# First attention of a two-layer kernel: values of two groups projected together, written-out step orders, transposes alternating with weighing matmuls

## Chip, cores and metric

The kernel runs on one core of one Trainium2 chip. The metric is the device time of one execution in microseconds, as the median of several runs.

## The reference

Two transformer layers on 1024 tokens of width 256. Here only the first attention matters: 16 query heads in 4 groups of 4, each group with one key head and one value head of 128, a batch of 1 as the kernel gets it, and causal softmax.

```python
q = (x @ wq).reshape(b, t, 16, 128); k = (x @ wk).reshape(b, t, 4, 128); v = (x @ wv).reshape(b, t, 4, 128)
scores = einsum('bhqd,bhkd->bhqk', q, repeat(k, 4)) / sqrt(128)      # keys after the query: -inf
out = softmax(scores) @ repeat(v, 4)                                  # per head
return out.reshape(b, t, 2048) @ wo
```

Behind it come a feed-forward layer whose weights are looked up in a table of 16 values by index, a second attention with 16 heads of 16, and a mixture of experts with a shared expert.

## The kernel before

**Number format.** Every large product is made of three matmuls of float32r parts: large by large, large by small, small by large. So whatever leaves PSUM for another product takes two steps: ScalarE copies the large part (names ending in h), VectorE subtracts it from PSUM for the small part (names ending in l). TensorE reads 128 x 128 weights for every matmul; `mm` (L1195) issues one, `mm3` (L1198) three, and all of them carry L1196 in the profile.

**Tiles.** P is 128; there are TT = 8 token tiles of 128 and KT = 2 tiles of the width. PSUM has 8 banks of 512 float32 columns: 0 to 3 for scores and projections, 4 and 5 for transposes (T_BANK), 6 for weighed values (O_BANK), 7 for outputs (Y_BANK).

**A group.** The attention runs over groups g = 0 to 3, the first three in a hardware loop, the last written out. A group is a list of steps in one order (STEPS, L87 to L127), and each engine takes the steps that concern it in that order:

- S i h: scores of token tile i and its causal width (i+1) x 128, for 4, 2 or 1 heads at once (22 units a group). After the products of each head one matmul of `identb` by `maskb` adds the causal mask on the last 128 columns. Two units fit in banks 0 to 3, so a unit waits for the exponentials of the one two before (L1277). A width over 512 is split by `key_chunks` (L60) into 512 and the rest: tile 4 has 512 + 128 columns.
- M i h: VectorE's minimum of (negated) scores (L940). E i h: ScalarE's exponential with the row sum (L701).
- T u j: four transposes (L1314) of the probabilities of query tile u and key block j, one for each head, into bank 4 or 5; then ScalarE's pth (L715) and VectorE's ptl (L953). T u u+1 transposes instead the reciprocal row sums rsum, broadcast, which ScalarE copies as rbc (L720). The reciprocal itself (L949) stands on VectorE ahead of the first T of each u.
- V u j: three matmuls of 512 columns add value block j times those probabilities into bank 6 (L1326 to L1328). It waits for ptl. After V u u VectorE scales the sum (on, L962), GpSimd (POOL) splits it (oh L578, ol L580), and O u, 12 matmuls of 256 columns, projects it with wo (L1251); VectorE adds it to acc (L966).
- N c: a chunk of the group's values, four token tiles by 128 columns, 24 matmuls of 128 columns (L1229 to L1239). N 0 and N 1 stand behind S 1 0 and before the first T. P c: a chunk of the next group's keys (c 0, 1) or queries (c 2 to 9), 6 matmuls of 512 columns (L1241 to L1248), near the end of the list. S 0 0 waits for all ten (L1275).
- L n: one of 32 look-ups a group for the feed-forward weights on VectorE: a compare (hit, L890) and a multiply-add into w0 (L899), about one a score unit and twelve at the end of the list. In the last group the P steps become W steps, which split finished weights (w0h L681, w0l L926).

**Other queues.** GpSimd splits wo at the start of a group, the outputs of each token tile, and between token tiles 4 and 5 the whole next wq, wk, wv of a group (1536 columns, L561 and L563). SyncE issues the next group's weights, each when the split of the one before is done (L489 to L496).

## Time and profile before

| | us |
|---|---|
| median of 3 runs (lowest to highest) | 834.58 (834.52 to 836.31) |
| the profiled execution | 842.95 |
| its span, first to last instruction | 841.1 |
| TensorE busy | 743.5 |
| VectorE busy | 606.3 |
| ScalarE busy | 401.7 |
| GpSimd busy | 156.6 |

The profiled execution takes 1.9 us more than its span, and is 8.4 us above the median of the runs without a profile. In the rows, PE is TensorE's matmuls, PEld its weight loads, DVE VectorE, ACT ScalarE, POOL GpSimd, SPq SyncE's queue. Matmuls are pipelined: a row's duration overlaps the next one's, so the cost of a matmul in a stream is read from start to start. A timeline row is start, duration, engine, line, operation, output<-inputs, shapes, count. A row of windows is the window and its length, then busy time (and instructions) of PE, PEld, DVE, ACT and POOL, the granted clock of TensorE (1.00 is 2.4 GHz), the share of DMA and its GB/s.

### The profile page before, as it was taken

What the parts mean: (1) busy time and instruction counts of PE and PEld (TensorE: products, weight loads), DVE (VectorE), ACT (ScalarE), POOL (GpSimd) and SP (SyncE); (2) the same over time, 40 slices, a digit from 0 to 9 for tenths busy, and PEclk for the clock granted to TensorE, in tenths of its full rate; (3) what the DMA queues carried; (4) which work ended last, traced back from release to release, by engine and by line L of the source; (5) the groups of instructions that cost most, each with busy time, mean ns of one, the idle gap of its engine ahead of it and who ended that gap; (6) DMA issues with size and microseconds to landing.
All of it is one profiled execution on the core that took longest, in us unless ns stands there. A gap on an engine that the chain in (4) does not pass through costs nothing.

```text
span 841.1 us, 12833 instructions
## 1 busy us (share of the span) xinstructions
PE 743.5 (88%) x4560; PEld 536.8 (64%) x4564; DVE 606.3 (72%) x1104; ACT 401.7 (48%) x820; POOL 156.6 (19%) x114
## 2 busy tenths in 40 slices
PE   1889999989899799899899968996988889999997
PEld 1678777878678678677787756885753444343334
DVE  6458898678988598987688893557456778686703
ACT  1445554454454464553545632253543345656684
POOL 6012411222310231312131112607110000000000
PEclk9999999999999999999999987997997999999999
DMA  6000010000100100000000004300994000000001
GB/s 203 0 30 2 1 39 1 26 28 0 38 0 0 42 12 0 0 0 0 1 1 1 1 1 110 91 1 1 194 184 74 1 2 1 2 1 3 1 2 51
DMA packets 10725, 24.12 MB, mean 29 GB/s; under 512 B 1784, under 2 KB 3832, under 8 KB 10544
## 3 DMA queue, kind: packets, MB, share of 16 engines
q1 hardware_dynamic: 10208, 21.09, 10.2%
q0 software_dynamic: 464, 2.38, 1.5%
q8 instruction: 26, 0.43, 0.2%
q14 instruction: 27, 0.22, 0.1%
HBM read 21.56 MB, written 4.19 MB: 31 GB/s over the span
## 4 chain that ended last, share of the span: by engine, by line
PE 61%; DVE 21%; issue 9%; ACT 8%; DMA 1%; SPq 1%; DVEq 0%; ACTq 0%
PE ps L1196 53%; PE ps L1314 6%; DVE low L1073 4%; DVE ptl L953 3%; DVE w L899 3%; DVE nmin L940 3%; ACT pt L822 2%; DVE hit L890 2%; ACT pth L715 2%; ACT prob L701 1%; DVE on L962 1%; DVE ql L919 1%; PE ps L1211 1%; DVE w0l L926 1%; ACT xact L800 1%
## 5 line engine op out<-in xcount | busy, mean ns | idle before, releaser
L701 ACT ACTIVATE prob<-ps,nmin 128x128 f32<-128x128 f32 (+7 forms) x128 | 94.3, 741 | 90.4 <-DVE nmin L940 89.5
L953 DVE TENSOR_TENSOR ptl<-ps,pth 128x512 fp32r<-128x512 f32 x144 | 98.2, 682 | 31.7 <-ACT pth L715 30.5
L715 ACT ACTIVATE pth<-ps 128x512 fp32r<-128x512 f32 x144 | 84.8, 596 | 66.8 <-PE ps L1314 66.8
L899 DVE SCALAR_TENSOR_TENSOR w<-hit,lut_sb,w 128x576 bf16 (+1 forms) x128 | 115.0, 898 | 1.2 <-DVE hit L890 0.5
L1073 DVE TENSOR_REDUCE low<-ps 128x1 f32<-128x512 f32 (+3 forms) x192 | 95.0, 550 | 26.2 <-PE ps L1196 25.9
L822 ACT ACTIVATE pt<-ps 128x512 f32<-128x512 f32 (+3 forms) x192 | 85.6, 494 | 54.0 <-PE ps L1196 53.0
L578 POOL CAST oh<-on 128x512 fp32r<-128x512 f32 x32 | 36.9, 1152 | 378.6 <-DVE on L962 378.6
L940 DVE TENSOR_REDUCE nmin<-ps 128x1 f32<-128x640 f32 (+6 forms) x88 | 90.0, 1023 | 19.0 <-PE ps L1196 19.0
L1314 PE MATMUL ps<-ident,prob 128*128 128x128 f32 x576 | 89.4, 281 | 14.6 <-DVE ptl L953 13.0
L1314 PEld LDWEIGHTS ps<-ident,prob 128*128 128x128 f32 x576 | 66.2, 143 | 33.0 <-DVE ptl L953 22.2
L1196 PE MATMUL ps<-pth,vh 128*128 128x512 f32 x144 | 69.3, 481 | 5.9 <-DVE ptl L953 5.8
L1196 PE MATMUL ps<-ks,qs 96*128 96x512 bf16 (+3 forms) x192 | 59.8, 340 | 6.5 <-DVE low L1073 5.4
L1196 PE MATMUL ps<-kh,qh 128*128 128x512 f32 (+3 forms) x192 | 61.6, 375 | 3.5 <-DVE ql L919 3.5
L1196 PE MATMUL ps<-qs,ks 99*128 99x512 bf16 (+3 forms) x192 | 59.2, 333 | 3.8 <-DMA qs<-rows 1.5
L1196 PE MATMUL ps<-maskb,identb 128*128 128x128 bf16 x256 | 58.6, 232 | 0.0
L1196 PE MATMUL ps<-pth,vl 128*128 128x512 f32 x144 | 57.5, 399 | 0.0
L1196 PE MATMUL ps<-ptl,vh 128*128 128x512 f32 x144 | 57.1, 396 | 0.0
L1196 PE MATMUL ps<-kl,qh 128*128 128x512 f32 (+3 forms) x192 | 57.0, 351 | 0.0
L1196 PE MATMUL ps<-kh,ql 128*128 128x512 f32 (+3 forms) x192 | 56.8, 350 | 0.0
L890 DVE TENSOR_SCALAR hit<-idxb 128x576 bf16<-128x576 bf16 x128 | 50.8, 397 | 0.1
L1196 PEld LDWEIGHTS ps<-qs,ks 99*128 99x128 bf16 x192 | 18.1, 98 | 46.9 <-ACT pt L822 32.9
L580 POOL TENSOR_TENSOR ol<-on,oh 128x512 fp32r<-128x512 f32 x32 | 41.6, 1299 | 2.6
(221 smaller groups left out, 1627.9 us busy)
## 6 DMA issues: line engine op xcount, KB each, us to landing
wq_st<-wqkv SPq DMA_DIRECT2D x4, 768.0 KB, 4.3
qs<-scratch SPq DMA_DIRECT2D x24, 128.0 KB, 10.7
ks<-scratch SPq DMA_DIRECT2D x24, 128.0 KB, 12.7
idx_st<-idx SPq DMA_DIRECT2D x4, 576.0 KB, 3.7
wo_st<-wo SPq DMA_DIRECT2D x4, 512.0 KB, 3.3
acc<-x SPq DMA_DIRECT2D x8, 128.0 KB, 2.4
w_st<-w SPq DMA_DIRECT2D x1, 1024.0 KB, 10.6
out<-acc SPq DMA_DIRECT2D x4, 256.0 KB, 2.2
```

What stands on the lines that cost most here:

```text
L578: pool.tensor_copy(oh[:, u % 2, :], on[:]).then_inc(osplit, 1)
L580: pool.tensor_tensor(ol[:, u % 2, :], on[:], f32(oh[:, u % 2, :]), ALU.subtract).then_inc(osplit, 1)
L701: ins = act.activation(prob[:, i % 2, h, 0:causal_width(i)], unit_scores(i, h0)[:, k, :], ACT.Exp, scale=-1.0, bias=nmin[:, i % 2, h:h + 1 ...
L715: act.activation(pth[:, b % PT_RING, :], src, ACT.Copy).then_inc(tr_h, 1)
L822: act.activation(pt1[:, n % PT1_RING, 0:q1 - q0], ps[:, n % AHEAD, 0:q1 - q0], ACT.Exp, scale=-1.0).then_inc(b_e, 1)
L890: dve.tensor_scalar(hit[:, n % 2, :], idxb[:, cols], float(n // 2), None, ALU.is_equal).then_inc(s_piece, 1)
L899: dve.scalar_tensor_tensor(out=piece, in0=hit[:, half, :], scalar=lut_sb[:, j:j + 1], in1=piece, op0=ALU.mult, op1=ALU.add).then_inc(s_pie ...
L940: dve.tensor_reduce(nmin[:, i % 2, h:h + n], unit_scores(i, h), AX_X, ALU.min).then_inc(nm, 1)
L953: dve.tensor_tensor(ptl[:, b % PT_RING, :], ps[:, T_BANK + m % 2, :], f32(pth[:, b % PT_RING, :]), ALU.subtract).then_inc(tr_l, 1)
L1073: dve.tensor_reduce(dst, ps[:, bank:bank + -(-width // BANK), :].rearrange("p b n -> p (b n)")[:, 0:width], AX_X, ALU.min).then_inc(a_min, 1)
L1196: return pe.matmul(out_, l, r, start=first, stop=last, skip_group_check=True, **kw)
L1314: ins = pe.transpose(o, src, ident[:])
```

## The change

- The order of a group's steps is written out as text, one order for even groups and one for odd ones, and the loop over groups is unrolled. The reciprocal is a step of its own (R u).
- Values: in an even group, 4 chunks N project two token tiles each for this group and the next (256 columns, 12 matmuls); odd groups have none. Their weights have their own tiles, transfers and splits; vl lies in the space of xn, which is free then. All value chunks use Y_BANK.
- Scores of tile 4 are cut into 320 + 320 columns in two banks, and VectorE and ScalarE read both. One mask matmul serves all heads of a bank: 1 for tile 0, 2 for tile 1, where it was 4 each.
- On TensorE, where a T step stands right before a V step of another entry, they alternate: transpose, weighing matmul, transpose, weighing matmul, two transposes, weighing matmul.
- Waits: chunk 0 and 2 of the next group's projections wait for the exponentials that free their banks; S 0 0 waits for the ninth chunk and S 2 0 for the tenth; weights are split by GpSimd in five pieces, after the outputs of token tiles 1 to 5, and each projection waits for its piece.

```diff
+PAIR = 2
+VCHUNKS = TT // 2
+PROJECTIONS = 2 + 2 * HG
+EVEN = """
+M00 L S00
+E00 L R0 S10
+M10 N0 E10 E20 M20 M22 S20
+T01 T00 N1 R1 S22
+S30
+T10 E22 V00 N2 R2 T12 V10 T11 T20 M30 N3 M32 S32
+E30 T21 V11 E32 T23 O0 T22 M40 M41 S40
+S41
+T30 E40 V20 L V21 V22 R3 L T31 T32 E41 M42 M43 O1 E42 L L M50 E43 S42
+S43
+T34 T33 L V30 S50
+V31 V32 R4 T40 M51 S51
+V33 L T41 T42 O2 V40 E50 L E51 T43 S52
+M52 S53
+M53 V41 T45 T44 O3 V42 V43 E52 E53 L L T50 M60 S60
+V44 L T51 T52 E60 S61
+M61 R5 V50 T53 E61 V51 V52 S62
+L L L M62 M63 T54 L L S63
+E62 E63 T56 O4 V53 M70 T55 S70
+V54 T60 E70 S71
+M71 V55 T61 E71 L T62 S72
+M72 T63 V60 V61 L O5 T64 R6 L T65 M73 V62 S73
+V63 V64 V65 E72 L T67 L L T66 E73 P0 P1 T70 L V66 P2 R7 T71 T72 P3 P4 T73 V70 V71 T74 L
+V72 V73 T75 T76 O6 L L L L P5 T78 T77 V74 V75 L P6 V76 V77 L P7 P8 P9 O7 L
+"""
+ODD = """
+E00 S00
+M00 M10 L R0 S10
+S20
+L E10 R1 M20 T01 T00 E20 S22
+M22 T10 E22 V00 L R2 T12 S30
+V10 M30 T11 E30 M32 S32
+T20 T21 V11 E32 R3 S40
+T23 M40 T22 M41 O0 T30 S41
+V20 V21 T31 V22 E40 E41 L T32 O1 S42
+S43
+V30 V31 M42 E42 L M43 L T34 T33 S50
+L V32 E43 M50 T40 T41 V33 S51
+E50 E51 M51 L R4 T42 S52
+M52 T43 L O2 V40 E52 M53 V41 S53
+L T45 V42 T44 S60
+V43 L E53 T50 M60 T51 S61
+V44 M61 T52 R5 O3 V50 V51 E60 S62
+E61 V52 L L M62 T53 M63 E62 S63
+E63 L O4 T54 V53 L T56 L M70 S70
+T55 T60 E70 L S71
+V54 V55 T61 T62 M71 S72
+M72 L L E71 R6 V60 V61 E72 T63 T64 V62 M73 S73
+L O5 L E73 T65 T67 L V63 L P0 V64 T66 T70 L P1 P2 V65 V66 T71 T72 R7 P3 L L V70 P4
+T73 T74 V71 O6 L V72 V73 L L T75 T76 V74 P5 T78 L T77 P6 V75 V76 V77 P7 P8 L P9 O7 L
+"""
...
+def group_steps(g):
+    if g < G - 1:
+        return STEPS[g % PAIR]
+    kept = [st for st in STEPS[g % PAIR] if st[0] != "P" or st[1] in (0, 2, 4, 6)]
+    return [("W", st[1] // 2) if st[0] == "P" else st for st in kept]
...
-            return c % 4 if c < PQK else (O_BANK, Y_BANK)[c - PQK]
+            return c % 4 if c < PROJECTIONS else Y_BANK
...
+        def score_chunks(i):
+            w = causal_width(i)
+            return [(0, w // 2), (w // 2, w // 2)] if BANK < w < BANK + 2 * P else key_chunks(i)
...
-            sp.dma_start(wq_st[:], wqkv0[0]).then_inc(s_wq, 16)
+            sp.dma_start(wq_st[:], wqk0[0]).then_inc(s_wq, 16)
+            sp.dma_start(wv_st[:], wv0[0]).then_inc(s_wv, 16)
...
+                sp.wait_ge(s_wsplit, 2 * QK_PIECES * g)
+                sp.dma_start(wq_st[:], wqk0[g]).then_inc(s_wq, 16)
+                if g % PAIR == 1 and g < G - 1:
+                    sp.wait_ge(s_wvsplit, g + 1)
+                    sp.dma_start(wv_st[:], wv0[g // PAIR + 1]).then_inc(s_wv, 16)
...
+            def split_qk(g, piece):
+                head = (HG, *range(HG))[piece]
...
+                pool.tensor_copy(wq_h[:, :, w], wq_st[:, :, w]).then_inc(s_wsplit, 1)
...
+                pool.tensor_tensor(wq_l[:, :, w], wq_st[:, :, w], f32(wq_h[:, :, w]), ALU.subtract).then_inc(s_wsplit, 1)
...
+                    if g < G - 1 and 1 <= u <= QK_PIECES:
+                        split_qk(g + 1, u - 1)
+                    if g < G - 1 and g % PAIR == 1 and u == 0:
+                        split_wv(g // PAIR + 1)
...
+                    elif st[0] == "R":
+                        u = st[1]
+                        dve.wait_ge(ex, g * len(SCORES) + softmax_end(u))
+                        dve.reciprocal(rsum[:, u % 2, :], ssum[:, u % 2, :]).then_inc(rc, 1)
...
-                if c == 0:
-                    pe.wait_ge(s_wsplit, 2 * g + 2)
-                if c >= PQK:
-                    pe.wait_ge(ya, g * TT + 1)
-                elif c >= 4:
-                    pe.wait_ge(pj_l, g * PJ + c - 3)
                 bank = ps[:, projection_bank(c), :]
                 if chunk[0] == "v":
-                    first = True
-                    for a in range(4):
-                        tok = slice((chunk[1] * 4 + a) * P, (chunk[1] * 4 + a + 1) * P)
-                        o = bank[:, a * P:(a + 1) * P]
-                        w = slice((HG + 1) * P, (HG + 2) * P)
+                    pe.wait_ge(s_wvsplit, 2 * (g // PAIR) + 2)
+                    pe.wait_ge(*y_free(("N", chunk[1]), g))
+                    for a in range(2):
+                        t = 2 * chunk[1] + a
+                        tok = slice(t * P, (t + 1) * P)
+                        o = bank[:, a * PAIR * P:(a + 1) * PAIR * P]
                         for kt in range(KT):
-                            ins = mm(o, xh[:, kt, tok], wq_h[:, kt, w], first, False)
-                            first = False
-                            ins = mm(o, xh[:, kt, tok], wq_l[:, kt, w], False, False)
-                            ins = mm(o, xl[:, kt, tok], wq_h[:, kt, w], False, a == 3 and kt == KT - 1)
+                            ins = mm3(o, xh[:, kt, tok], xl[:, kt, tok], wv_h[:, kt, :], wv_l[:, kt, :],
+                                      a == 0 and kt == 0, a == 1 and kt == KT - 1)
                 else:
+                    if g > 0 and c in (0, 2):
+                        pe.wait_ge(ex, g * len(SCORES) - 1 + c // 2)
+                    if c >= 4:
+                        pe.wait_ge(pj_l, PROJECTION_NO[(g, c - 4)] + 1)
                     half = chunk[-1]
                     head = HG if chunk[0] == "k" else chunk[1]
+                    pe.wait_ge(s_wsplit, 2 * (g * QK_PIECES + (0 if chunk[0] == "k" else head + 1)) + 2)
                     w = slice(head * P, (head + 1) * P)
                     tok = slice(half * BANK, (half + 1) * BANK)
...
                 ins.then_inc(pj, 1)
...
+                pe.wait_ge(*y_free(("O", u), g))
+                pe.wait_ge(s_wosplit, 2 * g + 2)
...
+            def score_unit(g, i, h):
+                n = SCORE_NO[(i, h)]
+                if n in (0, 2):
+                    pe.wait_ge(pj_l, PROJECTION_NO[(g, PROJECTIONS - 2 + n // 2)] + 1)
+                if n >= 2:
+                    pe.wait_ge(ex, g * len(SCORES) + n - 1)
+                tok = slice(i * P, (i + 1) * P)
+                s, bank_heads, w = 2 * (n % 2), heads_in_bank(i), causal_width(i)
+                for k in range(heads_at_once(i)):
+                    for q, part in ((qh, kh), (qh, kl), (ql, kh)):
+                        for b, (k0, m) in enumerate(score_chunks(i)):
+                            at = k % bank_heads * score_stride(i)
+                            mm(ps[:, s + k // bank_heads + b, at:at + m], q[:, h + k, tok], part[:, k0:k0 + m],
+                               k % bank_heads == 0 and q is qh and part is kh, False)
+                    if k % bank_heads == bank_heads - 1:
+                        _, m = score_chunks(i)[-1]
+                        bank = s + k // bank_heads + len(score_chunks(i)) - 1
+                        o = ps[:, bank, 0:bank_heads * score_stride(i)] if bank_heads > 1 else ps[:, bank, 0:m]
+                        o = o.rearrange("p (h k) -> p h k", h=bank_heads)[:, :, m - P:m]
+                        masks = maskb[:].rearrange("p (h k) -> p h k", h=1).broadcast_to([P, bank_heads, P])
+                        ins = mm(o, identb[:], masks, False, True)
+                ins.then_inc(sc, 1)
+            def turn_block(g, key, weighed=None):
+                u, j = key
...
+                for h in range(HG):
+                    o = ps[:, T_BANK + n % 2, h * P:(h + 1) * P]
+                    if is_block(key):
+                        src = prob[:, u % 2, h, j * P:(j + 1) * P]
+                    else:
+                        src = rsum[:, u % 2, h:h + 1].broadcast_to([P, P])
+                    ins = pe.transpose(o, src, ident[:])
+                    if weighed is not None:
+                        if h == 0:
+                            weigh_waits(g, *weighed)
+                        if h < 2:
+                            weigh_part(g, *weighed, h)
+                ins.then_inc(tr, 1)
+                if weighed is not None:
+                    weigh_part(g, *weighed, 2)
...
+            def weigh_waits(g, u, j):
+                b = g * BLOCKS + BLOCK_NO[(u, j)]
+                pe.wait_ge(tr_l, b + 1)
+                if u == j and j % 2 == 0:
+                    pe.wait_ge(pj_l, PROJECTION_NO[(g - g % PAIR, PROJECTIONS + j // 2)] + 1)
+                if j == 0 and g * TT + u > 0:
+                    pe.wait_ge(onorm, g * TT + u)
+            def weigh_part(g, u, j, part):
+                b = g * BLOCKS + BLOCK_NO[(u, j)]
+                r, of = b % PT_RING, slice(g % PAIR * P, (g % PAIR + 1) * P)
+                v, pt = ((vh, pth), (vh, ptl), (vl, pth))[part]
+                ins = mm(ps[:, O_BANK, :], v[:, j, of], pt[:, r, :], j == 0 and part == 0, j == u and part == 2)
+                if part == 2:
+                    ins.then_inc(pvb, 1)
...
+            def group(g):
+                kept = [st for st in group_steps(g) if st[0] in "PNSTVO"]
+                beside = {k: kept[k + 1][1:] for k in range(len(kept) - 1)
+                          if kept[k][0] == "T" and kept[k + 1][0] == "V" and kept[k + 1][1:] != kept[k][1:]}
+                for k, st in enumerate(kept):
                     if st[0] == "P":
                         project(g + 1, st[1])
                     elif st[0] == "N":
-                        project(g, PQK + st[1])
+                        project(g, PROJECTIONS + st[1])
                     elif st[0] == "S":
...
+                        score_unit(g, st[1], st[2])
                     elif st[0] == "T":
...
+                        turn_block(g, st[1:], beside.get(k))
+                    elif st[0] == "V" and k - 1 not in beside:
+                        weigh_block(g, st[1], st[2])
```

## Rows read from the trace of the kernel before

**Rows 1.** The page: its first line and the busy time of each engine.

```profile
span 841.1 us, 12833 instructions
...
PE 743.5 (88%) x4560; PEld 536.8 (64%) x4564; DVE 606.3 (72%) x1104; ACT 401.7 (48%) x820; POOL 156.6 (19%) x114
```

**Rows 2.** Windows by group: x instructions, PEclk the granted clock (1.00 is 2.4 GHz).

```profile
41.00:163.00 122.00, 112.95 (x691) 93.23 (x691) 99.29 (x161) 58.95 (x122) 27.87 (x20) 0.99 0.04 13
163.00:284.00 121.00, 112.73 (x690) 92.87 (x690) 99.94 (x161) 60.10 (x132) 27.66 (x20) 0.99 0.06 20
284.00:405.00 121.00, 111.82 (x695) 92.28 (x694) 98.94 (x160) 58.38 (x127) 27.87 (x20) 1.00 0.02 5
405.00:506.00 101.00, 88.72 (x517) 70.93 (x517) 88.34 (x147) 49.87 (x97) 17.49 (x15) 0.95 0.00 1
```

**Rows 3.** Waits of TensorE, 41 to 506 us: us in total, times, longest us.

```profile
PE ps L1314 <- DVE ptl L953: 14.4, 27, 1.3
PE ps L1314 <- DVE rsum L949: 11.7, 8, 2.1
PE ps L1196 <- DVE ptl L953: 5.8, 13, 1.9
PE ps L1196 <- DVE ql L919: 3.5, 4, 1.4
...
PE ps L1314 <- ACT prob L701: 1.2, 4, 0.4
PE ps L1196 <- POOL ol L580: 1.0, 3, 0.3
```

**Rows 4.** Timeline of TensorE, values of group 0: first and last of 48 matmuls.

```profile
45.05 0.31 PE L1196 MATMUL ps<-wq_h,xh 128*128 128x128 f32 x1
...
50.33 0.27 PE L1196 MATMUL ps<-wq_h,xl 128*128 128x128 f32 x1
```

**Rows 5.** Timeline of TensorE, one output projection: first and last of 12.

```profile
340.49 0.28 PE L1196 MATMUL ps<-wo_h,oh 128*128 128x256 f32 x1
...
341.81 0.28 PE L1196 MATMUL ps<-wo_h,ol 128*128 128x256 f32 x1
```

**Rows 6.** Timeline of TensorE, scores of tile 4: 512 and 128 columns in turn.

```profile
306.56 0.51 PE L1196 MATMUL ps<-kl,qh 128*128 128x512 f32 x2
306.90 0.50 PE L1196 MATMUL ps<-kh,ql 128*128 128x512 f32 x2
```

**Rows 7.** Timeline of TensorE, scores of tile 2: 384 columns.

```profile
177.34 0.34 PE L1196 MATMUL ps<-kh,ql 128*128 128x384 f32 x1
177.52 0.23 PE L1196 MATMUL ps<-maskb,identb 128*128 128x128 bf16 x1
```

**Rows 8.** Timeline of TensorE: a mask, four transposes, three weighing matmuls.

```profile
348.80 0.23 PE L1196 MATMUL ps<-maskb,identb 128*128 128x128 bf16 x1
348.87 0.61 PE L1314 MATMUL ps<-ident,prob 128*128 128x128 f32 x4
349.23 0.48 PE L1196 MATMUL ps<-pth,vh 128*128 128x512 f32 x1
349.55 0.40 PE L1196 MATMUL ps<-ptl,vh 128*128 128x512 f32 x1
349.78 0.40 PE L1196 MATMUL ps<-pth,vl 128*128 128x512 f32 x1
```

**Rows 9.** Windows: the start of group 0.

```profile
51.00:54.00 3.00, 1.90 (x9) 1.90 (x10) 0.78 (x2) 0.83 (x2) 0.00 (x0) 0.66 0.00 0
54.00:57.00 3.00, 3.00 (x16) 2.16 (x14) 2.06 (x4) 1.16 (x2) 0.00 (x0) 0.77 0.01 3
```

**Rows 10.** Timeline of all engines: GpSimd beside VectorE.

```profile
338.60 3.49 POOL L563 TENSOR_TENSOR wq_l<-wq_st,wq_h 128x1536 fp32r<-128x1536 f32 x1
339.16 3.54 DVE L899 SCALAR_TENSOR_TENSOR w<-hit,lut_sb,w 128x576 bf16 x1
```

**Rows 11.** Windows: the end of the last group.

```profile
480.00:506.00 26.00, 18.65 (x94) 13.88 (x94) 23.56 (x39) 10.38 (x17) 2.95 (x3) 0.87 0.00 1
```

More of the change, by code:

```diff
@@ L1334, in _ @@
                 project(0, c)
-            with pe.Fori(0, G - 1) as g:
-                group(g, True)
-            group(G - 1, False)
+            for g in range(G):
+                group(g)
             def w0_tile(which, kt, it):
```

306 lines of the change are left out of this document (131 added, 175 removed).

## Prediction

> **What bounds the kernel now.** I read the page's first lines, then busy times by stage, then TensorE's waits in the first attention, then single stretches of its timeline. The span is 841.1 us and TensorE is busy for 743.5 of it, VectorE for 606.3 [rows 1]. By stage [rows 2], the three full groups of the first attention take 122, 121 and 121 us and the last, without projections behind it, 101 us. A full group keeps TensorE busy for 112 to 113 us and VectorE for 99 to 100. So TensorE is first in line, with VectorE 12 us behind it. That second number decides how much can be won.
>
> The waits of TensorE from 41 to 506 us, in the six lines of [rows 3], add up to 37.6 us. Of this 20.2 us is for the small parts of transposed probabilities (ptl, 14.4 and 5.8), 11.7 us for the reciprocal sums at the start of groups (rsum), 3.5 us for the last projected queries (ql), and 2.2 us for the rest. Each is a wait in the order of the work, not a missing engine: VectorE has 21 idle us in every full group [rows 2].
>
> **The change, part by part.** The sum is made against the profiled execution, 842.95 us; it is 8.4 us above the median of the three runs, 834.58. I subtract the same saving from either.
>
> Values. Before, each group projects values with 2 chunks of 24 matmuls, 128 columns wide: 192 in all. 47 spacings lie between the first and last start of the 48 of one group, 45.05 and 50.33 us, 0.112 each [rows 4]. After, an even group projects for two groups, 4 chunks of 12 matmuls, 256 wide: 96 in all. Width 256 is shown by the output projection: 11 spacings from 340.49 to 341.81 us, 0.120 each [rows 5]. So 192 x 0.112 = 21.5 becomes 96 x 0.120 = 11.5 us: minus 10.0. It falls in the odd groups (minus 5.4 each); an even one pays 0.4 more. Half the width costs nearly the same, so the weight load, not the columns, sets the spacing. The Trainium skill, "TensorE: Matmul & The Clock Gate", section Back-to-back issue gap, gives for a lone stream columns over 2.4 GHz plus 2.5 ns, an estimate of 56 ns for 128 and 109 ns for 256 columns, by which this part would bring nothing; the same section says that with a load before each matmul both set the spacing, and rows 4 side with that.
>
> Scores of token tile 4 (640 keys). Each product is 512 + 128 columns now: 306.56 to 306.90 us, 0.34 [rows 6]. After, it is 320 + 320. The nearest widths are 256 (0.120) and 384, whose spacing is 0.18 (177.34 to 177.52) [rows 7]; between them lies 0.15, so 0.30 a product. 3 products x 4 heads x 4 groups = 48 at minus 0.045: minus 2.2 us, with ends of minus 4.8 (at 0.12) and plus 1.0 (at 0.18). The minimum and the exponential read as many elements as before: nothing.
>
> Masks. For tiles 0 and 1 one matmul masks all heads of a bank: 8 masks of a group become 3. One mask costs 0.07 us (348.80 to 348.87) [rows 8]. A wide one can cost what 512 columns cost, 0.23 [rows 8], or 256 columns, 0.12 each. 8 x 0.07 = 0.56 against 0.23 + 0.24: minus 0.1 a group, minus 0.4 us in all.
>
> Alternation. A pair is alternated only where a transposing step stands right before a weighing one: 12 times in an even group, 10 in an odd one, 13 in the last, 47 in all. Before, four transposes in a row take 0.36 us to the next start, the first weighing 0.32, the others 0.23 [rows 8]. Four narrow ones and three wide ones are 1.14 us together. Does mixing hide weight loads? Rows 6 are the nearest test: there wide and narrow alternate already, and 512 + 128 columns still cost 0.34, which is 0.23 plus the 0.11 of a narrow one in a row of its own kind. A narrow matmul exposes the load behind it wherever it stands, so I take zero. Ends: minus 5 us if each of the two moved transposes hid half of its 0.11 (47 x 2 x 0.055), plus 5 if switching cost as much. It also adds a wait: the weighing's ptl now stands behind the first transpose, with the other three queued behind it, and ScalarE's copy (L715) waits for the fourth. That copy comes two weighings later, 0.5 us, 47 times; it matters only where ScalarE's copy is next on the path, and is in the upper end.
>
> Start of a group. Rsum is waited for because VectorE takes the two value chunks before the reciprocal; now R stands on its own right behind the exponentials, and values are put between scores and transposes. Odd groups have no values there: after S00 and S10 the scores S20 wait for the first exponentials, and I leave 0.7 us a group for that. Of 11.7 us I take 9. After the first of these waits in group 0 TensorE also ran slow: granted 0.66 and 0.77 in two windows of 3 us [rows 9], 1.7 us of clock lost in that start. I take 3 us back over the starts, ends 0 and 5.
>
> End of a group. S00 now waits for the ninth projected chunk instead of the tenth, and one chunk costs 1.4 us (6 x 0.23): of 3.5 us I take 3. The wait for POOL's ol, 1.0 us, shrinks by 0.5, as one more projection covers it.
>
> Middle. 20.2 us of ptl waits remain. In the last 26 us of the last group VectorE is busy 23.6 [rows 11]: the look-ups there (12 before, 13 now behind S73) and the W steps fill it, and no order of the rest helps. Some 6 us of the waits lie in that tail and stay. Of the other 14 I take 7: in the new order transposes go in twos with scores between them and their weighing, but up to three look-ups in a row now stand ahead of some minima (19 or 20 of the 32 lie before S73, as the 20 before). Ends: 0 and 14.
>
> GpSimd. wq_l now takes one instruction of 3.49 us in each of three groups, and a look-up of VectorE beside it took 3.54 instead of some 0.8 [rows 10]. Split into five pieces of about 3.49/6 = 0.6 us each, one collision costs at most 0.6. VectorE gains up to 2.7 us three times; the ptl wait of TensorE behind it is already in the middle part, so I add 1 us. POOL's queue is otherwise as short of work as before: each piece, under a microsecond, stands ahead of one split of outputs. The Trainium skill, "SBUF — State Buffer", section on ports, calls this an exclusive lock held for a whole instruction; rows 10 agree.
>
> Moved DMAs: the value weights are a fifth queue entry (two transfers of 256 KB), the first loaded at the start behind the queries' weights and split last, the second asked for in group 0 and needed in group 2, and SP's other entries wait for the same splits as before; nothing. The value chunks now share the output's bank (Y) and each waits until ScalarE and VectorE have emptied it: at least one score unit or transposing step of over a microsecond lies between any two, so nothing. The written-out groups drop the loop; its turns at 163 and 284 us show no wait of their own among rows 3, so nothing.
>
> Sum: 10.0 + 2.2 + 0.4 + 9 + 3 + 3 + 0.5 + 7 + 1 = 36. But the saving shortens TensorE's part, while VectorE keeps its 99 us: a full group would fall to about 112 us with VectorE at 0.89 of it. Where two engines are that close, part of a removed wait comes back behind another one. VectorE was busy 0.82 of a full group, and TensorE lost 9 us of 121; I give back 6 us. That leaves **minus 30 us**: 813 for a profiled execution, 805 for the median.
>
> **Rivals.** (a) VectorE becomes the bound: odd groups, with 112 us of TensorE work less 6, end on VectorE's chain of minimum, exponential, copy, subtraction. For it: 99 us busy and the clusters of look-ups. Against it: 21 idle us a group. Then only the matmul savings, 12.6, and a few us of starts count: minus 8 to minus 18, 817 to 827. (b) More than forecast: the middle waits go altogether, nothing is given back, mixing hides loads. Minus 42 to minus 55, 780 to 793. (c) Slower: TensorE's clock falls inside groups. Waits of 1.5 to 2 us next to a row of transposes preceded the low clock at the starts [rows 3, 9], and the tail of the last group ran at a mean of 0.87 [rows 11]. The new order puts transposes in twos and leaves odd groups without the matmuls of the value projection between the first scores and the first transposes. At the low level the same work takes twice as long; if 80 of the 465 us ran at it, 40 us would be lost, more than the 30 gained: 845. It decides from 60 us at the low level on, a mean clock of 0.93 in the attention where 0.99 is shown [rows 2]. Against it: rows 2 grant 0.99 and 1.00 over full groups with all their waits and transposes. The Trainium skill, "TensorE: Matmul & The Clock Gate", section PE-mode transpose, says that transposes don't count as busy time in the way that matmuls do; by it longer rows of transposes would fall slow and alternated ones would not. (d) The change does not do what it says, since its 47 alternated pairs save nothing; that is in the forecast already.
>
> **How the numbers follow.** Forecast (minus 18 to minus 42) 0.62; (a) 0.19; (b) 0.09; (c) in a mild form that eats most of the gain or more, 0.10, of which slower by over 0.2% (about what a measurement tells from no change) 0.07 and the same 0.02. Faster 0.91, same 0.02, slower 0.07. The range takes the forecast, nearly all of (a) and the near end of (b): 790 to 825.
>
> **What would show it.** Right: 96 value matmuls about 0.12 us apart; scores of 320 columns 0.15 apart; 1.14 us for an alternated pair; rsum waits under 3 us in all, ql under 1; full groups of 110 to 114 us with VectorE near 0.89. Wrong: an alternated pair far from 1.14 us; a granted clock under 0.95 in the groups; VectorE at 0.95; ptl waits above 20 us.

## The result, and the profile after

The changed kernel takes 793.53 us, median of 4 runs (791.06 to 796.00), beside 835.44 us for the kernel before on the same chip: a ratio of 0.9497, 95% interval 0.9459 to 0.9534. The forecast was 805 (790 to 825), a saving of 30 us; measured were 42. Here and below, ratios and intervals are of fast executions alone: one that takes over 1.5% more than the fastest of its kernel is left out, which concerns one execution each in experiments 9 and 10 and three of six in experiment 11. The profiled execution took 796.0 us, 47 less than the 842.95 of before (span against span the same: 841.1 to 793.9).

The page of the changed kernel, as [rows 1]:

```profile
span 793.9 us, 11911 instructions
...
PE 717.5 (90%) x4448; PEld 519.0 (65%) x4448; DVE 596.8 (75%) x1104; ACT 395.2 (50%) x818; POOL 158.1 (20%) x150
```

TensorE lost 116 weight loads (of its matmuls 112 in the records, as four of before are missing: 96 value matmuls and 20 masks) and 26 us of busy time, VectorE 9.5 us, and no engine gained any to speak of. The windows by group, cut exactly at the first scores of each group (columns as in [rows 2]; the last ends at the first matmul of the feed-forward layer):

```profile
40.70:150.00 109.30, 107.28 (x660) 88.82 (x660) 95.10 (x161) 58.22 (x124) 24.33 (x26) 1.00 0.04 13
150.00:253.00 103.00, 100.80 (x615) 83.44 (x613) 93.62 (x158) 55.29 (x118) 28.98 (x30) 1.00 0.06 18
253.00:363.80 110.80, 107.22 (x661) 88.75 (x660) 97.79 (x162) 56.35 (x122) 28.14 (x28) 1.00 0.03 11
363.80:462.50 98.70, 89.99 (x542) 73.54 (x540) 88.27 (x149) 52.16 (x112) 18.12 (x16) 0.95 0.00 1
```

In each full group TensorE is now busy for all but 2 to 4 us. Cut at the same places, the groups of before took 118.6, 118.3, 117.7 and 108.8 us, the windows of [rows 2] being rounder and their lengths therefore a little other. So the groups gave 9.3, 15.4, 6.9 and 10.1 us, 41.7 in all: from 463.4 to 421.7 (in the experiments below I call this sum "the attention"). The rest of the program, 336.3 us from there to the end, took 331.5. Waits of TensorE, 40 to 463 us, as [rows 3]:

```profile
PE ps L1397 <- DVE ptl L1043: 4.1, 6, 1.4
PE ps L1397 <- DVE rsum L1038: 4.0, 3, 1.5
PE ps L1285 <- DVE on L1052: 2.2, 3, 1.6
PE ps L1285 <- DVE ptl L1043: 2.2, 2, 1.7
PE ps L1285 <- ACT prob L794: 1.8, 2, 0.9
PE ps L1285 <- DVE vl L1006: 1.2, 2, 0.6
```

They sum to 15.5 us where [rows 3] sum to 37.6 (a seventh line of before, 1.7 us for w0l at the end of the last group, isn't in them), and they come 18 times where those came 59 times. The waits for ptl fell from 20.2 to 6.3 us, those for rsum from 11.7 to 4.0, those for ql (3.5) and POOL's ol (1.0) are gone; those for on and vl are new, 3.4 us, 1.9 of it at the starts of the even groups and the rest near the end of the last.

The value matmuls of the changed kernel, TensorE's timeline, second and last of a chunk of 12, as [rows 4]:

```profile
44.19 0.28 PE L1285 MATMUL ps<-wv_l,xh 128*128 128x256 f32 x1
...
45.38 0.28 PE L1285 MATMUL ps<-wv_h,xl 128*128 128x256 f32 x1
```

10 spacings in 1.19 us, 0.119 each, as forecast. And an alternated pair, as [rows 8]; first the changed kernel, then, for the same work in the plain order, the kernel of the first experiment:

```profile
125.01 0.27 PE L1397 MATMUL ps<-ident,prob 128*128 128x128 f32 x1
125.04 0.48 PE L1285 MATMUL ps<-pth,vh 128*128 128x512 f32 x1
125.36 0.27 PE L1397 MATMUL ps<-ident,prob 128*128 128x128 f32 x1
125.38 0.48 PE L1285 MATMUL ps<-ptl,vh 128*128 128x512 f32 x1
125.70 0.38 PE L1397 MATMUL ps<-ident,prob 128*128 128x128 f32 x2
125.84 0.47 PE L1285 MATMUL ps<-pth,vl 128*128 128x512 f32 x1
126.15 0.39 PE L1285 MATMUL ps<-xh,wq_h 128*128 128x512 f32 x1
```

```profile
119.13 0.60 PE L1397 MATMUL ps<-ident,prob 128*128 128x128 f32 x4
119.48 0.48 PE L1285 MATMUL ps<-pth,vh 128*128 128x512 f32 x1
119.80 0.40 PE L1285 MATMUL ps<-ptl,vh 128*128 128x512 f32 x1
120.03 0.39 PE L1285 MATMUL ps<-pth,vl 128*128 128x512 f32 x1
120.26 0.39 PE L1285 MATMUL ps<-xh,wq_h 128*128 128x512 f32 x1
```

Read from the first start to the start of what follows: 1.14 us alternated, 1.13 plain. A wide matmul behind a transpose takes 0.32 us to the next start instead of 0.23, but it starts 0.03 us behind that transpose, which in a row of its own kind takes 0.11: the sum is nearly the same. The medians of all 47 pairs are 1.15 and 1.14 us. It is otherwise where the weighing still has to wait, as in the second pair of group 0 of the changed kernel:

```profile
55.54 0.27 PE L1397 MATMUL ps<-ident,rsum 128*128 128x128 f32 x1
56.13 0.47 PE L1285 MATMUL ps<-pth,vh 128*128 128x512 f32 x1 [0.32 <-DVE on L1052]
...
57.23 0.27 PE L1397 MATMUL ps<-ident,prob 128*128 128x128 f32 x1
```

It takes 1.69 us, and 1.14 in plain order (50.82 to 51.96 us in the kernel of the first experiment): the wait now stands behind the first transpose, and the other three stand behind the wait. The 47 pairs together take 63.6 us alternated and 59.9 plain.

### The profile page after: what moved, and what is told of

Its sections match the earlier page's. It is cut to its first block, busy times and chain, and to the rows that moved or that the text cites. A ratio compares the mean times of both kernels' runs of the same rounds, so it can differ in the third digit from the quotient of the medians.

```text
span 793.9 us, 11911 instructions
## 1 busy us (share of the span) xinstructions
PE 717.5 (90%) x4448; PEld 519.0 (65%) x4448; DVE 596.8 (75%) x1104; ACT 395.2 (50%) x818; POOL 158.1 (20%) x150
## 3 DMA queue, kind: packets, MB, share of 16 engines
q1 hardware_dynamic: 10496, 21.09, 10.1%
## 4 chain that ended last, share of the span: by engine, by line
PE 67%; DVE 23%; ACT 5%; issue 3%; DMA 1%; SPq 1%; DVEq 0%; ACTq 0%
PE ps L1285 58%; PE ps L1397 8%; DVE w L991 4%; DVE low L1162 4%; DVE nmin L1032 3%; DVE ptl L1043 3%; ACT pt L914 2%; DVE hit L982 2%; DVE xn L957 1%; DVE on L1052 1%; ACT pth L808 1%; ACT xact L892 1%; DVE idxb L987 1%; DVE stats L943 1%; DVE xhid L1219 0%
## 5 line engine op out<-in xcount | busy, mean ns | idle before, releaser
L991 DVE SCALAR_TENSOR_TENSOR w<-hit,lut_sb,w 128x576 f32<-128x576 bf16 x128 | 108.5, 848 | 1.4
L1397 PE MATMUL ps<-ident,prob 128*128 128x128 f32 x576 | 98.2, 278 | 3.4 <-DVE ptl L1043 2.8
L665 POOL CAST oh<-on 128x512 fp32r<-128x512 f32 x32 | 27.3, 854 | 331.8 <-DVE on L1052 331.8
L1397 PEld LDWEIGHTS ps<-ident,prob 128*128 128x128 f32 x576 | 71.4, 142 | 19.0 <-DVE ptl L1043 8.5
L1285 PE MATMUL ps<-kh,qh 128*128 128x512 f32 (+4 forms) x192 | 62.8, 381 | 1.8 <-ACT prob L794 1.8
L1285 PE MATMUL ps<-ptl,vh 128*128 128x512 f32 x144 | 61.5, 427 | 0.0
L1285 PE MATMUL ps<-kh,ql 128*128 128x512 f32 (+4 forms) x192 | 55.4, 343 | 0.0
L1285 PE MATMUL ps<-kl,qh 128*128 128x512 f32 (+4 forms) x192 | 55.4, 343 | 0.0
L1285 PE MATMUL ps<-maskb,identb 128*128 128x128 bf16 (+2 forms) x236 | 53.2, 230 | 0.0
L982 DVE TENSOR_SCALAR hit<-idxb 128x576 bf16<-128x576 bf16 x128 | 46.0, 359 | 0.1
```

What stands on the lines that cost most here:

```text
L665: pool.tensor_copy(oh[:, u % 2, :], on[:]).then_inc(osplit, 1)
L982: dve.tensor_scalar(hit[:, n % 2, :], idxb[:, cols], float(n // 2), None, ALU.is_equal).then_inc(s_piece, 1)
L991: dve.scalar_tensor_tensor(out=piece, in0=hit[:, half, :], scalar=lut_sb[:, j:j + 1], in1=piece, op0=ALU.mult, op1=ALU.add).then_inc(s_pie ...
L1285: return pe.matmul(out_, l, r, start=first, stop=last, skip_group_check=True, **kw)
L1397: ins = pe.transpose(o, src, ident[:])
```

## The experiments

Each kernel is compared with the kernel before on the same chip, and the ratio is to that. Its medians were 838.39 us beside the first four kernels, 842.9 beside the next four, 838.59 beside the last four.

**1. No alternation.** The changed kernel with each transposing and each weighing step whole, in the same order.

```diff
-                        turn_block(g, st[1:], beside.get(k))
-                    elif st[0] == "V" and k - 1 not in beside:
+                        turn_block(g, st[1:])
+                    elif st[0] == "V":
```

> The changed kernel with the four transposes and the three weighing matmuls of a pair one behind the other again, all steps in the same order. Theory (a narrow matmul exposes the load behind it wherever it stands; the changed trace shows 319 + 29 ns around each moved transpose, the same sum): no difference, 792 to 796 us, clock in the groups as granted now (1.00, 1.00, 1.00, 0.95). Rival (rows of transposes let the clock fall, or mixing hides loads): 3 to 15 us slower, with a granted clock under 0.98 in a full group.

Measured: 793.1 us (786.11 to 794.68), ratio 0.944 [0.9394, 0.9485]. The attention took 415.1 us (107.6, 101.8, 109.3, 96.4), 6.6 less than in the changed kernel, a mean of 0.14 us a pair. It isn't spread over the pairs, as their medians show. Side by side from step to step, 1.0 of the 1.6 us of group 0 arise in its first two pairs and the steps right behind them, and as much in group 2; the rest comes at single later waits, and 2.0 of the 2.3 us of the last group come at and behind a pair at 445 us that waits 1.6 us, with a granted clock down to 0.50 from 447 to 450 us, where the kernel without alternation keeps 1.00. The three full groups, at a clock of 1.00 in both kernels, account for 4.3 us.

The rest of the program took 341.3, 9.8 more. It is lost in the expert stage, behind all changed code, by TensorE's clock; the windows that answer to each other, first in the changed kernel, then without alternation:

```profile
581.00:651.00 70.00, 58.19 (x330) 27.02 (x328) 52.70 (x115) 29.36 (x53) 0.00 (x0) 0.98 0.18 32
```

```profile
570.00:640.00 70.00, 60.95 (x279) 25.54 (x278) 49.19 (x105) 26.52 (x47) 0.00 (x0) 0.83 0.24 36
```

Matmuls there: 330 against 279 in the same 70 us, at a granted clock of 0.98 against 0.83. Over whole executions, the two with a mean clock of 0.987 took 786.11 and 787.99 us, the four at 0.967 to 0.974 took 793 to 795; the changed kernel's were at 0.981 to 0.983. So what the attention gave was mostly taken by the clock later, and nearly no difference of the totals is left.

**2. Values in narrow matmuls.** The changed kernel with two matmuls of 128 columns for each of 256.

```diff
-                        for kt in range(KT):
-                            ins = mm3(o, xh[:, kt, tok], xl[:, kt, tok], wv_h[:, kt, :], wv_l[:, kt, :],
-                                      a == 0 and kt == 0, a == 1 and kt == KT - 1)
+                        for side in range(PAIR):
+                            c0 = slice(side * P, (side + 1) * P)
+                            for kt in range(KT):
+                                ins = mm3(o[:, c0], xh[:, kt, tok], xl[:, kt, tok], wv_h[:, kt, c0], wv_l[:, kt, c0],
+                                          a == 0 and kt == 0 and side == 0, a == 1 and kt == KT - 1 and side == 1)
```

> The changed kernel with each 256-column value matmul cut into two of 128 columns, same chunks and order (192 instead of 96 matmuls). Theory (weight load sets the spacing): value matmuls 0.112 apart, 10 us slower, all of it in groups 0 and 2 (5 us each). Rival (those starts have slack because the first exponentials are waited for): 3 to 6 us slower, with longer chunks eaten by shorter waits.

Measured: 799.46 us (797.93 to 800.86), ratio 0.9549 [0.9501, 0.9598]; attention 427.0 (112.8, 102.8, 114.0, 97.4), 5.4 us more. The ratio is 0.005 to 0.011 above those of the changed kernel (0.9497, and 0.9437 in experiment 8), 4 to 9 us, and its interval overlaps the first of them; the groups are the surer reading. The even groups pay 3.6 and 3.1, not 5.0 each, and the waits for rsum fell from 4.0 to 2.7 us: at the start of an even group the value matmuls fill time in which TensorE would wait for the first reciprocal sums. The odd groups are untouched, as they have no values (102.8 against 102.9; the last was 1.3 shorter).

**3. Tile 4 in 512 + 128 columns again.**

```diff
-            return [(0, w // 2), (w // 2, w // 2)] if BANK < w < BANK + 2 * P else key_chunks(i)
+            return key_chunks(i)
```

> The changed kernel with the scores of tile 4 in chunks of 512 and 128 columns as before. Theory: 48 products at 0.34 instead of 0.30 us, 2 us slower. Rival (the first exponentials and minima of a tile over two banks cost as much as is saved): within 1 us.

Measured: 792.05 us (791.06 to 793.99), ratio 0.9461 [0.9423, 0.9498]; attention 421.3. No difference from the changed kernel. From the start of a head's products to its mask, mean of 16, I read 1.04 us in this kernel and 0.94 in the changed one, so the matmuls themselves take about 1.6 us more in 16 heads; the time doesn't show it. (The kernel before had 0.99, which isn't comparable: most of these heads stand behind a wide matmul there and behind a transpose in the new order, and a first product behind a transpose takes 0.32 us instead of 0.24 to the next start.)

**4. The kernel before, written out.** Its three loops over groups unrolled, nothing else.

```diff
-            with pe.Fori(0, G - 1) as g:
+            for g in range(G - 1):
...
```

> The kernel before with its loop over groups written out, nothing else. Theory: no difference, 833 to 837 us. Rival (registers and the loop's turn cost something at each step): 2 us or more faster than before.

Measured: 836.97 us, ratio 0.9989 [0.9955, 1.0022]; attention 462.8 against 463.4. The loop costs nothing.

**5 and 6. The old order in the changed kernel.** EVEN and ODD were replaced by the list that the rules of before give, with N0 behind E10, N1 to N3 ahead of S20, S22 and S30, and each R right ahead of its first T; everything else is the changed kernel's. The start of an even group:

```diff
-M00 L S00
-E00 L R0 S10
-M10 N0 E10 E20 M20 M22 S20
-T01 T00 N1 R1 S22
...
+S00 M00 E00 S10 M10 E10 N0 R0 T01 T00 L N1 S20 M20 R1 T10 E20 V00 L T12
+N2 S22 M22 T11 E22 V10 L N3 S30 M30 R2 T20 E30 V11 L T21 O0 S32 M32 T23
...
```

In that order almost every V stands behind a T, so 132 pairs alternate in the first of the two kernels (experiment 5). In the second (experiment 6) none does; it has the edit of experiment 1 on top.

> The changed kernel with the rule-made order of before in every group (the four value chunks of even groups after the first score units, R right ahead of the first T of each tile); values, widths, masks, split pieces and alternation as changed, so that now 33 pairs or so alternate in a group. Theory (of the 42 us, 12 are matmul work and the rest is the order): 815 to 825 us, ptl waits back above 15 us. Rival (the narrower work alone frees the chain): under 805 us.

> The same, but nothing alternates. In the changed order 47 alternated pairs cost 6.6 us of the attention (0.14 each). Theory (each alternated pair costs about that): the attention is 15 us or more shorter than with the same order and some 130 alternated pairs. Rival (alternation costs only where its wait for ptl bites): within 6 us of it.

Measured: 828.94 us (826.53 to 832.39), ratio 0.9841 [0.9797, 0.9885], attention 460.2; and without alternation 816.66 (812.77 to 824.10), ratio 0.9698 [0.9660, 0.9736], attention 445.7. Two readings. Alternating the 132 pairs costs 14.5 us of attention and 12.3 of time: here the cost is in the time as well. Again it is waits and not spacing: the medians of a pair are 1.16 and 1.15 us, while the waits of TensorE in the attention sum to 44.9 us alternated and 34.9 plain. And against the changed kernel in the same chip's runs (experiment 8), the old order without alternation is 22.6 us slower; against the new order without alternation it has 31 us more of attention (445.7 against 413.6 to 415.1). Waits of TensorE in the second kernel, 38 to 510 us:

```profile
PE ps L1371 <- DVE rsum L1012: 13.7, 6, 3.2
PE ps L1371 <- DVE ptl L1017: 9.6, 24, 1.3
PE ps L1259 <- DVE ptl L1017: 7.3, 15, 1.9
```

The same three take 10.3 us in the changed kernel. With the matmuls, masks, splits and the reciprocal of the change, the waits of [rows 3] are still nearly all there: it is the order that removes them.

**7. The even order in odd groups too,** without its N steps.

```diff
-E00 S00
-M00 M10 L R0 S10
-S20
-L E10 R1 M20 T01 T00 E20 S22
...
+M00 L S00 E00 L R0 S10 M10 E10 E20 M20 M22 S20 T01 T00 R1 S22 S30
...
```

> The changed kernel with the even order in odd groups too, without its value chunks. Theory (odd groups need an order of their own, since the value chunks fill the start of an even one): odd groups 2 to 4 us longer each, 797 to 801 us. Rival (one order would have done): within 1 us.

Measured: 816.73 us (812.68 to 820.94), ratio 0.9705 [0.9655, 0.9754]; 22.6 us over experiment 8 on the same chip; groups 109.2, 112.6, 112.4, 107.0, so 9.7 and 8.3 us more in the odd ones, some three times what was expected. Windows and waits of TensorE at the start of group 1, first in this kernel:

```profile
153.00:156.00 3.00, 1.20 (x11) 0.95 (x9) 2.96 (x7) 0.00 (x0) 0.00 (x0) 1.00 0.86 343
156.00:159.00 3.00, 1.07 (x5) 0.82 (x3) 0.91 (x2) 2.92 (x12) 0.00 (x0) 0.67 0.02 8
159.00:162.00 3.00, 3.00 (x11) 1.89 (x10) 1.24 (x2) 1.11 (x4) 0.00 (x0) 0.50 0.00 0
162.00:165.00 3.00, 3.00 (x14) 2.01 (x13) 0.40 (x2) 0.19 (x1) 0.00 (x0) 0.69 0.00 0
```

```profile
PE ps L1259 <- ACT prob L768: 2.8, 2, 1.9
PE ps L1371 <- DVE rsum L1012: 1.8, 1, 1.8
```

Then in the changed kernel:

```profile
156.00:159.00 3.00, 2.05 (x15) 1.79 (x15) 2.99 (x8) 1.93 (x7) 0.00 (x0) 1.00 0.80 263
159.00:162.00 3.00, 2.91 (x19) 2.15 (x18) 2.08 (x4) 2.41 (x8) 0.00 (x0) 1.00 0.07 28
162.00:165.00 3.00, 3.00 (x17) 2.14 (x17) 3.00 (x6) 1.49 (x4) 2.36 (x3) 1.00 0.03 5
```

```profile
PE ps L1397 <- DVE rsum L1038: 1.2, 1, 1.2
PE ps L1285 <- ACT prob L794: 0.9, 1, 0.9
```

Without the value matmuls the even order leaves TensorE waiting for 4.6 us, in pieces of up to 1.9, and busy for only 2.3 of the 6 us from 153 on. Then it is busy all the time for six more, at a clock granted down to 0.50, its low level of 1.2 GHz: 25 matmuls from 159 to 165 us, where the changed kernel has 36. In the changed kernel the odd order puts S20 ahead and waits 2.1 us in pieces of at most 1.2, and the clock stays at 1.00. Over the whole of group 1 the waits are 7.7 us in 7 pieces, where the changed kernel has 2.1 in 2, and a mean clock of 0.97 over 112.6 us is another 3.4: 9.0 of the 9.7 us.

Part of it is VectorE's. The even order puts a look-up ahead of M10, and with it the conversion of the indices, which here runs beside GpSimd's subtraction for wo_l (148.97 to 151.73 us):

```profile
150.03 2.32 DVE L961 CAST idxb<-idx_st 128x1152 bf16<-128x1152 int32 x1
```

In the changed kernel it stands behind M10 and takes 0.75 us (at 154.54). In group 2, an even one, it takes 2.35 us there too (at 255.40), but value matmuls fill part of the time.

**8. The changed kernel again,** beside 5 to 7.

> The changed kernel once more, for the comparison in one call and the scatter of its parts: attention 421 to 422 us from the first scores to the first feed-forward matmul, and what follows 331 us or, where the clock falls in it, up to 340.

Measured: 794.11 us (791.32 to 799.95), ratio 0.9437 [0.9399, 0.9475]; attention 421.4, rest 331.9.

**9. The kernel before with its first reciprocal of a group early,** ahead of the value chunks on VectorE.

```diff
+                        if st[1] == 0:
+                            dve.wait_ge(ex, g * len(SCORES) + softmax_end(0))
+                            dve.reciprocal(rsum[:, 0, :], ssum[:, 0, :]).then_inc(rc, 1)
...
-                        if key == FIRST_ENTRY[key[0]]:
+                        if key == FIRST_ENTRY[key[0]] and key[0] > 0:
```

> The kernel before with one move: VectorE takes the reciprocal of tile 0 ahead of the two value chunks, not behind them. Theory (the first rsum wait of each group, 1.5 us, is this order and drags the clock with it): those four waits vanish, 6 to 8 us faster than before. Rival (the next wait takes its place: the tile's exponentials or the weighing that needs the values): under 3 us.

Measured: 829.62 us (825.21 to 838.98), ratio 0.9852 [0.9790, 0.9915]; attention 458.8, 4.6 less than before. The rest took 327.7, 8.6 less, at a granted clock of 0.98 where the profile of before has 0.94; this edit doesn't touch it, so the time can't be put down to the move. Its waits of TensorE for rsum:

```profile
PE ps L1317 <- DVE rsum L952: 8.6, 4, 2.2
```

Four of the eight waits for rsum are gone, 3.1 us. The other four, 2.2 us long, are for the second reciprocal of a group, and it is late too, in VectorE's order: its exponentials end at 51.6 us, but it stands behind a conversion of indices, a look-up and a minimum.

```profile
59.10 0.17 DVE L952 RECIPROCAL rsum<-ssum 128x4 f32<-128x4 f32 x1
```

**10. GpSimd splits a group's five heads at once,** after token tile 4.

```diff
-                    if g < G - 1 and 1 <= u <= QK_PIECES:
-                        split_qk(g + 1, u - 1)
+                    if g < G - 1 and u == 4:
+                        split_whole(g + 1)
...
```

> The changed kernel with the next keys' and queries' weights split by GpSimd in one piece of each kind between token tiles 4 and 5, as before (1280 columns). Theory (a look-up beside it waits for its end): one look-up of 2.5 to 3 us in each of three groups, 1 to 3 us slower. Rival (the new order has slack there): within 1 us.

Measured: 804.72 us (798.39 to 810.90), ratio 0.9567 [0.9512, 0.9622], which is 11 us over experiment 8 and 6 over the first measurement of the changed kernel, whose interval it overlaps; attention 429.4 (113.0, 105.8, 113.1, 97.4), so 3.8, 2.9 and 2.2 us more than in the changed kernel's first profile in the three groups that split, and nothing more in the last. The profiled execution is the longest of the four, 810.9 us, with 341.3 us outside the attention at a clock of 0.93, so only the attention is read from it; of its groups, 0 and 1 ran at 0.98 where the changed kernel had 1.00, 1.7 us each. Timeline, all engines:

```profile
316.29 2.95 POOL L649 TENSOR_TENSOR wq_l<-wq_st,wq_h 128x1280 fp32r<-128x1280 f32 x1
...
316.80 3.05 DVE L998 SCALAR_TENSOR_TENSOR w<-hit,lut_sb,w 128x576 f32<-128x576 bf16 x1
```

and the waits of TensorE:

```profile
PE ps L1404 <- DVE ptl L1050: 9.9, 6, 2.8
```

The look-up takes 3.05 us where the mean is 0.85 (3.05 and 3.50 in the two groups before), VectorE's subtraction for ptl stands behind it, and TensorE's wait for ptl grows from 4.1 to 9.9 us: one wait of 2.8, 1.8 and 2.8 us in each of the three groups, where the changed kernel has 0.6, none and 0.6. In the changed kernel the subtraction of one piece takes 0.73 to 0.74 us (one 1.35) and the longest look-up 1.88.

**11. No alternation, again,** to see whether the totals agree.

> The first experiment again. Theory (alternation costs 6.6 us of the attention; in most executions a fall of the clock in the expert stage hid the gain): attention 415 us again; executions with a mean clock of 0.987 at 784 to 788 us, those at 0.974 or under at 793. Rival (the attention's difference was chance): attention 421 us.

Measured: 793.93 us (784.29 to 799.05), ratio 0.9389 [0.9323, 0.9456] from the three shortest of its six executions; attention 413.6 (7.8 less than in experiment 8), rest 337.1 (5.2 more). The interval overlaps that of experiment 8, and with all six executions the means give 0.945, beside 0.943 in experiment 8. As expected, the attention is shorter again; the totals show no difference.

**12. Short look-ups.** The changed kernel with VectorE's compares and multiply-adds over 288 of 576 columns: half of the first feed-forward layer's weights stay zero.

```diff
-                piece = w0[:, g * PIECE + half * (PIECE // 2):g * PIECE + (half + 1) * (PIECE // 2)]
+                piece = w0[:, g * PIECE + half * (PIECE // 2):g * PIECE + half * (PIECE // 2) + PIECE // 4]
...
```

> The changed kernel with each look-up and its compare over half the columns (288 instead of 576): half of the first feed-forward weights stay zero. VectorE does some 18 us less in a group. Theory (VectorE is the bound only in the tail of the last group and at single places): groups 0 to 2 are 1 to 4 us shorter each, the last 7 to 10 us. Rival (VectorE now bounds the full groups too): they are 8 us or more shorter each.

Measured: 779.52 us (776.16 to 784.87), ratio 0.9291 [0.9233, 0.9349]; attention 407.8. The windows of its first and last group:

```profile
36.90:142.90 106.00, 105.61 (x660) 89.25 (x660) 85.65 (x160) 58.45 (x124) 21.93 (x26) 1.00 0.04 13
...
351.50:444.70 93.20, 87.40 (x541) 71.48 (x539) 77.73 (x149) 51.99 (x112) 17.27 (x16) 0.98 0.00 1
```

With 9.5 to 10.5 us less of VectorE in each group (18 were expected), a full group is 1.6 to 4.5 us shorter, and in group 0 TensorE is then busy for 105.61 of 106.00 us: that is the end of what VectorE can hold back. The last group, whose tail the look-ups fill, gives most, 4.3 to 5.5, where 7 to 10 were expected.

## Why the prediction was right, and where it wasn't

The direction, the mechanism (TensorE's waits in the order, and its narrow matmuls) and the range held. The size came out 12 us short, and the terms of the sum were off on both sides, so that part of the errors cancelled. The full groups, forecast at 110 to 114 us, took 109.2, 102.9 and 110.9.

- **Values, minus 10: right in the trace** (0.119 us a spacing, 96 matmuls). Undoing only the width costs 5.4 us of attention and 4 to 9 of time, since part of the wide ones' advantage, at the start of an even group, had gone into a wait. Width is what the step named, and the weight load sets the spacing: by the lone-stream rule of the Trainium skill, "TensorE: Matmul & The Clock Gate", section Back-to-back issue gap, the width would have brought nothing, and experiment 2 excludes that here.
- **Scores of tile 4, minus 2.2: mis-sized.** The spacing of 320 columns, 0.15, was right. 0.34 less 0.30 is 0.04 and not 0.045, so 48 products give 1.9; experiment 3 shows 1.6 in the trace, and nothing in the time.
- **Masks, minus 0.4:** not measured apart; 8 masks a group became 3.
- **Alternation, nothing: right in the spacing, failed in the wait.** A pair takes the 1.14 us of the forecast (medians of 1.15 alternated and 1.14 plain). But the prediction itself says that the weighing's wait now stands behind the first transpose with the other three queued behind it, and it put this at nothing but a share of the upper end. The runs show it at 6.6 to 7.8 us of attention (experiments 1 and 11), and 14.5 in the old order (experiments 5 and 6), where the listed waits alone grow by 10.0. That lies beyond the upper end given, plus 5.
- **Start of a group, minus 9 and minus 3 of clock: nearly right.** Rsum waits fell by 7.7 us. They ended at 4.0, over the 3 that I named. The clock came back as taken: groups 0 and 1 went from a mean of 0.986 to 1.00, 3.4 us. The reason given, that VectorE takes two value chunks ahead of the reciprocal, held for half only: experiment 9 removes just that and the waits fall by 3.1. The other half is the second reciprocal of a group, which in the old order stands on VectorE behind a look-up and a minimum (59.10 us in experiment 9); the new order moves it too, and puts work for TensorE in between, but no run tells these two apart.
- **End of a group, minus 3.5:** these waits are gone, 4.5 us in [rows 3]. The new waits for on and vl, 3.4 us, are not there but at the starts of the even groups and in the last group's tail; I had not named them.
- **Middle, minus 7: the term that was mis-sized most.** The waits for ptl fell by 13.9 us, the end of the range I gave. I took it that 6 us of them lay in the last group's tail and would stay, which held: 5.3 us in its last 26 before, 4.9 after. Of the rest, 14.9 us, I took half, and all but 1.4 went. Besides, a wait costs more than its idle time. TensorE's timeline of the kernel before, a mask and the transposes behind it (in brackets the idle time listed and what ended it):

```profile
322.89 0.23 PE L1196 MATMUL ps<-maskb,identb 128*128 128x128 bf16 x1
323.62 0.65 PE L1314 MATMUL ps<-ident,prob 128*128 128x128 f32 x4 [0.50 <-DVE ptl L953]
```

  Between the two starts lie 0.73 us, of which 0.50 are listed and 0.07 are the mask's own [rows 8]: 0.16 more. The difference is the part of the mask's 0.23 us that in a stream lies under the next matmul. With 59 waits down to 18 that is an estimate of 7 us, worked out from this one, that no term of the sum had.
- **GpSimd, minus 1: mis-sized.** In the new order it is 8 us of attention and 6 to 11 of time (experiment 10). The collision was priced by VectorE's lost time of 2.7 us three times and then written off against the middle. In the new order VectorE's delay reaches TensorE nearly whole: look-ups of 3.0 to 3.5 us instead of 0.85, and waits longer by 1.8 to 2.2. In the order of before the wait behind the same collision was 1.2 us (344.57 us), so what the pieces bring without the new order, which no run shows, may be less.
- **Give back 6, as VectorE becomes the second bound: failed.** Experiment 12 takes some 10 us of VectorE out of a group and wins 1.6 to 4.5 in the full ones. VectorE at 0.87 to 0.91 held back 2 to 4 us, which the waits left over already contain. With this went rival (a).
- **The rest of the program, minus 4.8 us: not foreseen.** Nothing there was changed; the stage behind the attention ran at a granted clock of 0.83 in its first 20 us where before had 0.72, and in the 80 us from the 60th on at 0.94 where before had 0.87. This is no property of the change that a run shows: with the same code there, the rest took 331.5, 331.9, 341.3 and 337.1 us in the profiles of the changed kernel and of the one without alternation.
- **Rival (c), the low clock at odd starts:** its mechanism exists (experiment 7), and the change avoids it, by an order of its own for odd groups. **Rival (b)** came nearest to the measured size, for two of its three reasons: the middle waits went almost altogether and nothing was given back; mixing hid no loads.

Put together on the attention: the changed matmuls, splits and reciprocal in the old order gave 17.7 us (463.4 to 445.7, experiment 6), the new order 31 (to 413.6 to 415.1, experiments 1 and 11), and alternation took back about 7. The traces account for the first two, from the first scores to the first matmul of the feed-forward layer. Waits of TensorE: 37.9 us in 59 pieces before, 34.9 in 53 in experiment 6, 14.9 in 16 in experiment 1. So the 31 us are 20.0 of waits, an estimated 6 of their restarts, and 5 of clock (means of 0.985 and 0.996). Of the 17.7, 3.0 are waits and an estimated 2 restarts and clock; what is left, 12.5, is what the forecast had for values, scores and masks, 12.6.

In whole times the order is worth less, 23 us (816.66 against 793.1 and 793.93), since the rest of the program took 337 to 341 us in the new order without alternation and 328 in the old.

Two things stay open. Why the kernel without alternation meets the low clock in the expert stage in both of its profiled executions, and by their mean clock in most of the others, though it is the same code there; its whole time shows no difference from the changed kernel's (all executions counted, 0.945 of before twice, beside 0.943 in experiment 8), though its fastest execution is the fastest seen of the full computation, 784.29. And how the 31 us of the order divide over its start, middle and end: each order was tried whole (by group they are 8.0, 9.5, 7.5 and 5.5), and smaller pieces were not.

## What to carry to other kernels

When an engine is busy for nine tenths and waits in many short pieces, the order of the steps can be worth more than the steps: here 31 of 42 us of the attention, and it must be fitted again for every group whose content differs, since the same order without the value matmuls cost 8 to 10 us in a group. Don't put a matmul that may have to wait into a row that others wait for, even where the mixed row costs no time by itself; and widen by packing two groups' weights where the loads set the spacing. Price a blocked engine by what waits behind it, with the restart of each wait, and not by its own lost time; and measure every part of a bundle alone, since this one carried a part that cost time.

## What the runs showed that was not expected

- Alternating four transposes with three 512-column matmuls costs next to nothing by itself, 1.15 us instead of 1.14, and yet 6.6 to 7.8 us of the attention, by a few waits that then hold up the transposes too.
- Taking it away leaves the granted clock at 1.00 in the three full groups, though transposes then stand four in a row. The Trainium skill, "TensorE: Matmul & The Clock Gate", section PE-mode transpose, says that transposes don't count as busy time in the way that matmuls do, by which such rows would be the ones in danger; no fall of the clock behind them shows in these groups.
- A stage that no edit touched, the experts, ran at a mean granted clock of 0.83 or of 0.98 over 70 us, and the executions of that kernel at a mean clock of 0.967 to 0.974 were 5 to 9 us longer than those at 0.987: as much as the smaller parts of this change bring.
- One GpSimd subtraction of 2.95 us stretched a VectorE look-up beside it from 0.85 to 3.05 us; three such cost the new order 8 us of attention.
